# Decoder kernel: longer lags in two layers, projections written out with their norm, and output projection and ternary weights in one block

**Trace summary.** One profiled execution on the slowest core, in us unless ns is written; L12 is line 12 of the kernel. 1 busy time (PEld: TensorE's weight loads), 2 busy tenths in 40 slices (PEclk: granted clock), 3 DMA queues, 4 the chain that ended last, 5 costly groups with the idle time before them and its releaser, 6 DMA issues. The chain is left out here.

```text
span 5851.1 us, 81350 instructions
## 1 busy us (share of the span) xinstructions
PE 4834.2 (83%) x24371; PEld 3106.2 (53%) x24457; DVE 3811.5 (65%) x6395; ACT 2880.8 (49%) x5213; POOL 2115.0 (36%) x2664
## 2 busy tenths in 40 slices
PE   6788836999758999989999999999998665888857
PEld 3556623555435666666666666666666332444423
DVE  5677654322247877777787777777776245888757
ACT  5555352111025655555565565565565214777633
POOL 3455501020225545545545445545544053000100
PEclk8899977999878999999999999999999788999989
DMA  2111014244431111121111111111110034111110
GB/s 63 30 30 29 2 40 170 71 154 154 153 112 57 38 54 41 43 65 47 45 54 41 54 54 47 45 49 44 45 54 23 25 126 152 54 54 54 42 63 25
DMA packets 355941, 365.91 MB, mean 63 GB/s; under 512 B 100528, under 2 KB 253616, under 8 KB 354320
## 3 DMA queue, kind: packets, MB, share of 16 engines
q1 hardware_dynamic: 335856, 286.73, 16.5%
q0 software_dynamic: 19744, 74.99, 3.7%
HBM read 264.76 MB, written 96.86 MB: 62 GB/s over the span
## 5 line engine op out<-in xcount | busy, mean ns | idle before, releaser
L1915 POOL TENSOR_TENSOR delta_rule_suffix<-delta_rule_suffix,delta_rule_prefix 128x256 f32<-128x256 f32 x448 | 498.3, 1112 | 1093.6 <-ACT delta_rule_prefix L2011 844.3
L2292 PE MATMUL delta_rule_level<-delta_rule_qk_second,delta_rule_k_first 128*128 128x128 f32 x3072 | 449.3, 292 | 111.6 <-DVE delta_rule_L_small L2103 105.9
L2292 PEld LDWEIGHTS delta_rule_level<-delta_rule_qk_second,delta_rule_k_first 128*128 128x128 f32 x3072 | 401.6, 202 | 165.1 <-DVE delta_rule_qk_second L2114 116.3
L2268 PE MATMUL delta_rule_proj<-delta_rule_hT,delta_rule_w_qkv 128*128 128x512 f32 x1024 | 466.6, 599 | 0.0
L311 POOL TENSOR_TENSOR scan_hc<-scan_hs,scan_c_rows 128x512 f32<-128x512 f32 x256 | 334.7, 1313 | 283.8 <-DVE scan_hs L478 266.1
L478 DVE TENSOR_TENSOR_SCAN scan_hs<-scan_decay,scan_inp 128x512 f32<-128x512 f32 x256 | 308.3, 1215 | 196.3 <-PE scan_inp L540 92.2
L2114 DVE TENSOR_TENSOR delta_rule_qk_second<-delta_rule_qk,delta_rule_prefix 128x512 f32<-128x512 f32 x448 | 370.8, 828 | 47.9 <-issue 12.7
L2172 DVE TENSOR_TENSOR delta_rule_prefix<-delta_rule_prefix 128x256 f32<-128x256 f32 x448 | 304.6, 680 | 114.8 <-PE delta_rule_level L2280 58.4
L2119 DVE SCALAR_TENSOR_TENSOR delta_rule_qk<-delta_rule_proj,delta_rule_conv_w,delta_rule_qk 128x511 f32<-128x511 f32 (+2 forms) x384 | 287.3, 748 | 124.4 <-ACT delta_rule_qk L1990 104.3
L1906 POOL TENSOR_TENSOR delta_rule_k_first<-delta_rule_qk,delta_rule_suffix 128x256 f32<-128x256 f32 x384 | 304.4, 793 | 139.2 <-PE delta_rule_level L2280 93.6
L2784 DVE TENSOR_REDUCE attend_top<-attend_scores 128x1 f32<-128x512 f32 x512 | 327.1, 680 | 42.2 <-DMA delta_rule_inv_beta<-beta_dram 42.2
(11 more groups left out here) (472 smaller groups left out, 11298.7 us busy)
## 6 DMA issues: line engine op xcount, KB each, us to landing
parts_dram<-qkv_parts POOLq DMA_DIRECT2D x64, 512.0 KB, 10.5
moe_w_d<-in_w_down SPq DMA_DIRECT2D x39, 512.0 KB, 4.4
scan_c_rows<-bc_dram SPq DMA_DIRECT2D x64, 256.0 KB, 3.5
delta_rule_w_qkv<-in_kda_wq SPq DMA_DIRECT2D x64, 256.0 KB
delta_rule_w_qkv<-in_kda_wk SPq DMA_DIRECT2D x64, 256.0 KB
delta_rule_w_qkv<-in_kda_wv SPq DMA_DIRECT2D x64, 256.0 KB
delta_rule_inv_beta<-beta_dram SPq DMA_DIRECT2D x64, 256.0 KB, 4.1
delta_rule_w_o<-in_kda_wo SPq DMA_DIRECT2D x64, 256.0 KB, 5.1
```

The costliest lines, as they stand in the source:

```text
L1915: pool.tensor_tensor(first, first, whole_second, ALU.mult).then_inc(suffix_done, 1)
L2268: last = pe.matmul(to, w_qkv[p][:, i, k, :], hT[:, b % 2, k, :], start=(k == 0), stop=(k == DT - 1))
L2292: last = pe.matmul(level_ps[(i + 1) % 2][:, c, :], left, qk_second[:, i % 2, :, c * CHUNK // 2:(c + 1) * CHUNK // 2], start=True, stop=True)
```

**Old kernel.**

| what | before |
|---|---|
| median of 3 runs | 5854.55 us (5823.76 to 5856.55) |
| the profiled execution's own time | 5852.71 us |
| its span | 5851.1 us |
| TensorE matmul, busy | 4834.2 us (83%) |
| TensorE weight load, busy | 3106.2 us (53%) |
| VectorE, busy | 3811.5 us (65%) |
| ScalarE, busy | 2880.8 us (49%) |
| GpSimd, busy | 2115.0 us (36%) |
| mean granted clock of TensorE | 0.928 of full speed |
| stores of `parts_dram` | 64 of 512 KB each |

**Computes.**

```python
x = x + selective_scan(_layernorm(x), ...)     # conv, softplus, scan over 512 steps, 16 states, 512 channels
x = x + smooth_quant_expert(_layernorm(x), ...)  # two int8-style linears per batch with a silu gate between
x = x + mixture_of_experts(_layernorm(x), ...)
x = x + delta_rule(_layernorm(x), ...)
# cross attention, 32 heads of 16, context 512 x 256
q = (x @ Wq).reshape(b, n, 32, 16)
k, v = jnp.split(ctx @ Wkv, 2, axis=-1)
q = apply_axial_rope(q, pos_map); k = apply_axial_rope(k, ctx_pos_map)
w = jax.nn.softmax(einsum('bqhd,bkhd->bhqk', q, k) * 0.25, axis=-1)
x = x + einsum('bhqk,bkhd->bqhd', w, v).reshape(b, n, 512) @ Wout + bout
# BitLinear, hidden 1408: activations rounded to 8 bits a row, weights to -1, 0, 1
scale = 1.0 / clip(mean(abs(w)), 1e-05); wq = clip(round(w * scale), -1, 1) / scale
x = x + bitlinear(silu(bitlinear(h, w1)) * bitlinear(h, w2), w3)
```

**Change tried.** In the scan the sum over states lags three units in place of two, and the transposes of `du` come ten slots after their projection in place of eight. In the smooth-quantised layer the work of a job is spread over four rounds of slots in place of three. The norm, the rotary tables and the projections of the attention become one block without loops; each part of q and k is stored once, so that 6 stores a batch stand in place of 16. The attention loads queries with three DMAs for each head from SyncE and keys with three from GpSimd. The output projection and the making of the ternary weights become one block. `ternary_ffn` is the old code in a function of its own.

```diff
@@ scan
+    SUM_LAG = 3
-        ROWS_AT, TURN_AT, CONV_AT, DT_AT, BC_AT, COLS_AT, Z_AT, Z_STEP, DU_LAG = 1, 3, 9, 18, 20, 22, 24, 6, 8
+        ROWS_AT, TURN_AT, CONV_AT, DT_AT, BC_AT, COLS_AT, Z_AT, Z_STEP, DU_LAG = 1, 3, 9, 18, 20, 22, 24, 6, 10
-                        if j == Z_AT + Z_STEP * k + DU_LAG - 2:
+                        if j == Z_AT + Z_STEP * k + 6:
-                    if u >= 2:
-                        gather(*divmod(u - 2, UNITS))
-                    if n == RING + 2 and u > STATE:
+                    if u >= SUM_LAG:
+                        gather(*divmod(u - SUM_LAG, UNITS))
+                    if n == SUM_LAG + 4 and u > STATE:
                         turn_y(b * DT + k - 1)
@@ smooth-quantised layer
-            OUT_SLOT, SILU_SLOT, ACT_SLOT, STATS_SLOT, SCALE_SLOT = 2, 4, 6, 6, 7
+            XMAX_SLOT, WMAX_SLOT, ROOT_SLOT, INVERSE_SLOT, SCALE_SLOT = 0, 1, 2, 3, 4
+            LAST_SLOT, SPREAD_SLOT, ACROSS_SLOT, PRODUCT_SLOT, OUT_SLOT, SILU_SLOT, ACT_SLOT = 1, 2, 3, 4, 5, 7, 9
+            def later(stage):
+                return lambda slot, i: stage(SLOTS + slot, i)
-                        else:
-                            dve.wait_ge(rounded_done, m + 1)
...
+                        elif q > 0:
+                            take_rounded(i, q - 1)
...
-                            if q > 0:
-                                turn_back(i, q - 1)
+                            if q > 1:
+                                turn_back(i, q - 2)
...
-                    pipeline(scales, quantize, output)
+                    pipeline(scales, quantize, output, later(output))
@@ projections
-            layer_norm(nc, g, "xattn", hT)
-            rotary_tables(nc, g, cos, sin)
-            project_qkv(nc, g, hT, v_tiles, cos, sin)
+        project_qkv(nc, g, v_tiles)
...
-                        for w in range(2):
-                            for at, pair in enumerate(PART_PAIRS):
-                                pool.dma_start(g["parts_dram"][w, at, bass.ds(2 * bb + half, 1)].rearrange("o c p s -> p (o c) s"),
-                                               parts[:, half, w, pair[w], :, :]).then_inc(parts_stored, 16)
+                        for w in range(2):
+                            for part in range(PARTS):
+                                pool.dma_start(g["parts_dram"][w, part, b].rearrange("c p s -> p c s"),
+                                               parts[:, b % 2, w, part, :, :]).then_inc(parts_stored[b % 2], 16)
...
+                measure(0)
+                make_angles()
+                for t in range(AHEAD):
+                    normalize(t)
+                dve.wait_ge(tables_made, 1)
+                for t in range(NT):
+                    b, i = divmod(t, TPB)
+                    for w in range(2):
+                        rotate(t, w)
+                    if t > 0:
+                        for w in range(2):
+                            split(t - 1, w)
+                    if i == 0 and b + 1 < B:
+                        measure(b + 1)
+                    if t + AHEAD < NT:
+                        normalize(t + AHEAD)
@@ attention: SyncE, then GpSimd
-                        for stack, source in ((q_stack, q_dram), (k_stack, k_dram)):
-                            sp.dma_start(stack[:, s, :], source[:, bass.ds(n, 1), at, :].rearrange(
-                                "e o d s -> (e o) d s")).then_inc(stack_loaded[s], 16)
+                        for a in range(PARTS):
+                            lo, hi, width = repeat(a)
+                            sp.dma_start(q_stack[lo:hi, s, :], q_dram[a:a + 1, bass.ds(n, 1), at, :].rearrange(
+                                "e o d s -> (e o) d s").to_broadcast([width, X_DIM, S])).then_inc(queries_loaded[s], 16)
+                def load_keys(n, j):
+                    s = j % RING
+                    at = slice(head(j) * X_DIM, (head(j) + 1) * X_DIM)
+                    pool.wait_ge(scores_done, TPB * (n * H + j + 1))
+                    for a in range(PARTS):
+                        lo, hi, width = repeat(a)
+                        pool.dma_start(k_stack[lo:hi, s, :], k_dram[0:width, bass.ds(n, 1), at, :].rearrange(
+                            "e o d s -> (e o) d s")).then_inc(keys_loaded[s], 16)
@@ output projection, with the ternary weights: ScalarE, TensorE, VectorE
+                share(0)
+                share(1)
+                magnitude(0)
+                share(2)
+                round_weights(0)
+                magnitude(1)
+                root(0)
+                share(3)
+                round_weights(1)
+                root(1)
+                magnitude(2)
+                root(2)
+                round_weights(2)
+                root(3)
...
+                for b in range(B):
+                    out(b, 0)
+                    out(b, 1)
+                    if 2 <= b + 1 < B:
+                        turn(b + 1)
+                    if b != 2:
+                        add_up(min(b, 2))
+                    out(b, 2)
+                    out(b, 3)
...
+                for b in range(B):
+                    add(b, 0)
+                    add(b, 1)
+                    if 2 <= b + 1 < B:
+                        divide(b + 1)
+                    if b != 2:
+                        mean(min(b, 2))
+                    add(b, 2)
+                    add(b, 3)
+                    measure(b)
+                    if 0 < b < 3:
+                        clip(b - 1)
+                    if b == 2:
+                        normalize(0)
+                        normalize(1)
+                    elif b == 3:
+                        normalize(2)
+                normalize(B - 1)
+                clip(2)
```

More of the change, by code:

```diff
@@ L681, in output @@
                             last.then_inc(spread_done, 1)
-                    pipeline(scales, scales, output)
+                    pipeline(scales, scales, output, later(output))
                 @block.vector
@@ L757, in output @@
                             dve.tensor_tensor(actT[:, b], silu[:, p], up[:, p], ALU.mult).then_inc(act_ready, 1)
-                    pipeline(stats, quantize, output)
+                    pipeline(stats, quantize, output, later(output))
                 @block.scalar
@@ L822, in output @@
                             act.activation(silu[:, p], gate[:, p], ACT.Silu).then_inc(silu_done, 1)
-                    pipeline(scale, quantize, output)
+                    pipeline(scale, quantize, output, later(output))
                 @block.tensor
@@ L2401 @@
 PARTS = 3
-PART_PAIRS = [(a, b) for a in range(PARTS) for b in range(PARTS) if a + b < 2 * PARTS - 2]
+PAIRS = PARTS * PARTS - 1
 FREQUENCIES = [10000.0 ** (-i / HALF) for i in range(HALF)]
@@ L2433, in rotary_tables @@
         quarter = sc.sb("quarter", [P, NT, AXES, HALF])
[L2434 to L2475, removed]
+        cos = sc.sb("cos", [P, NT, ANGLES])
+        sin = sc.sb("sin", [P, NT, ANGLES])
         wq = sc.sb("wq", [P, DT, D])
         wkv = sc.sb("wkv", [P, CT, 2 * D])
-        h_tile = sc.sb("h_tile", [P, 2, DT, P])
-        ctx_tile = sc.sb("ctx_tile", [P, 2, CT, P])
+        ctx = sc.sb("ctx", [P, 2, CT, S])
         products = sc.sb("products", [P, 2, 4, D // 2])
@@ L2498, in project_qkv @@
         parts_done = sc.sem("parts_done")
-        parts_stored = sc.sem("parts_stored")
+        parts_stored = [sc.sem(f"parts_stored{j}") for j in range(2)]
         SCALES = (float(X_DIM) ** -0.5, 1.0)
@@ L2509, in _ @@
                 sp.dma_start(wkv[:], g["wkv"].rearrange("(k p) n -> p k n", p=P)).then_inc(w_loaded, 16)
[L2510 to L2515, removed]
+                for b in range(B):
+                    if b >= 2:
+                        sp.wait_ge(qkv_done, 2 + TPB * (b - 1))
+                    sp.dma_start(ctx[:, b % 2, :, :], g["ctx_T"][b].rearrange("(k p) t -> p k t", p=P)).then_inc(ctx_loaded[b % 2], 16)
@@ new lines, in _ @@
+                for t in range(AHEAD):
+                    turn_h(t)
+                pe.wait_ge(w_loaded, 32)
+                project(0)
+                for t in range(NT):
+                    if t + 1 < NT:
+                        project(t + 1)
+                    for w in range(2):
+                        pe.wait_ge(rotated_done, 4 + 2 * t + w + 1)
+                        if t > 0:
+                            pe.wait_ge(rest_done, 2 * (t - 1) + w + 1)
+                        for k in range(DT):
+                            last = pe.transpose(turned_ps[w][:, k, :], rotated[:, w, k * P:(k + 1) * P], g["ident"][:])
+                        last.then_inc(turned, 1)
+                    if t + AHEAD < NT:
+                        turn_h(t + AHEAD)
@@ new lines, in measure @@
+                def measure(b):
+                    at = slice(b * TPB, (b + 1) * TPB)
+                    for t in range(b * TPB, (b + 1) * TPB):
+                        dve.bn_stats(stats[:, t, :], g["x"][:, t, :])
+                    dve.drain()
```

(100 more changed lines are left out.)

853 lines of the change are left out of this document (420 added, 433 removed).

**Forecast.** It named no single bound for the kernel: waits between engines, with projection tiles bound by TensorE. Gains of 73, 28, 35 and 22 us, attention nothing, sum to 158, giving 5697; forecast 5700 us, range 5645 to 5765.

**Outcome.** Change in run time: -3.0%.

The kernel after took 5674.61 us (median of 4 runs, 5659.17 to 5688.01); the kernel before, run beside it, 5855.55 us. The ratio is 0.9702, with a 95% interval of 0.9663 to 0.9740: 3.0% faster. The profiled execution took 5684.37 us, span 5682.7 us (before: 5852.71 and 5851.1), at a mean granted clock of 0.936 (before 0.928).

The account below looks back on a forecast made before the run.

Parts of the forecast that it names:

- The start of the projections: Norm and projections: normalising one batch first while weights load brings the first rotation about 35 us earlier.
- The sum of this stage: Norm and projections: start, buffer wait, stores and transposes together were forecast to give net 73 us.
- The wait for the third batch's buffer: Projections: ScalarE's 27.8 us wait for the third batch's buffer goes entirely, as its 16 stores become 6.
- The fewer stores: End of projections: of 39.8 us between last copy and attention, about 18 go with ten stores.
- The tiles stay bound by TensorE; four more transposes in each give back some 8 us: Projection tiles: TensorE remains the limit, and four more transposes per tile cost some 8 us of the gain.
- The scan: Scan: a lag of three units hides half of TensorE's 54 us wait for GpSimd's product, limited to 22 us.
- the later part: Scan: its later part was said to be already full, holding the scan's gain to 22 us.
- The smooth-quantised layer: TensorE's 84 us wait for rounded rows and ScalarE's 51 us for smoothing overlap; one more round is paid: 35 us.
- The output projection and ternary weights: Last addition into x to quantised layer, 51.5 us: side work moves under the matmuls, net 28 us.
- the price under the matmuls: Output projection: VectorE's clips between additions stall TensorE's two output buffers by about 9 us.
- The attention: Attention: heads wait between TensorE and ScalarE, not for loads, so six loads a head instead of two cost nothing.
- the rival that GpSimd's issuing of keys would slow the heads: Attention: key loads cost over 1.3 us a head, eating the gain, near 5875 us; chance of any slower result 0.03.

**Why the prediction was near, and where its steps missed.**

The kernel is 3.0% faster because TensorE stands idle less, 858.5 us of the span in place of 1016.9, and the time comes from three stages: the norm and the projections of the attention gave 96.2 us of the 168.4 between the two spans, the scan 46.5, the smooth-quantised layer 28.2. The output projection gave 11.0, the attention took 9.5. The forecast was 5700 us, from a sum of 158; the median measured was 5674.61. The two spans differ by 168.4 us and the medians (5855.55 and 5674.61) by 180.9. The sum was near partly by luck, because its misses had both signs: 24.5 us too little in the scan and 23 in the projections, against 17 too much in the output projection, 9.5 in the attention and 7 in the smooth-quantised layer.

**The start of the projections, forecast 35 us earlier, right within 5 us.** From the first statistics to the first rotation: 51.9 us before, 21.2 after, 30.7 less. The forecast took the norm of one batch first and the weight loads meanwhile, and so it is: the weights' first load is issued 0.5 us after the first statistics, before 33.5 us after them. No run took the start apart.

**The sum of this stage, forecast 73 us: its terms give more.** The start (35), the buffer wait (27.8), the fewer stores (18) and the transposes (8) add up to 88.8 us; the forecast took 16 off without a reason. Measured were 96.2.

**The wait for the third batch's buffer, forecast to go because 16 stores become 6: it went, but the fewer stores were not needed for it.** ScalarE's wait of 27.8 us is gone, but it also stays away with 16 stores in the new kernel. The old kernel with one semaphore for each half of the buffer, and all its stores, took 255.7 us for this stage in place of 280.8. What the forecast had wrong is the cause it named, and it did not see the one that was enough by itself: the old wait for the third batch's half was a count of 32 stores on one semaphore, so it asked for the second batch's stores too, when only the first batch's 16 had to be out. The last of those 32 was issued at 4783.4 us, and ScalarE went on at 4786.8. Whether six stores under the old semaphore would have ended the wait was not run; it would probably have shortened it. The transfers ran at 288 GB/s there, so six of 512 KB take some 11 us from 4756 on, where ScalarE stood ready at 4759: as an estimate from these rows, 8 us of wait or a little more would be left of the 27.8. The Trainium skill, "DMA: Bandwidth & Descriptors", section "Why a DMA increments its semaphore by 16 and not by 1", asks for "One semaphore per in-flight slot, not one per stream", there so that a wait can't pass too early; here the same rule is worth 25.1 us of the stage, as a wait that ends too late.

**The fewer stores, forecast 18 us at the end: right there, and as much again was missed.** From ScalarE's last copy to the table load of the attention there are 22.0 us, before 39.8: 17.8 less. With 16 stores a batch put back into the new kernel the stage took 28.3 us longer, 16 of them at the end and 14 among the tiles (the attention's first maximum then follows the table load 2 us sooner). The 14 stand behind GpSimd: it takes 0.75 us to issue one store, 12 us for a batch's 16, and the splitting of the next tile stands behind them, for which VectorE then waits 21.7 us in place of 2.1. The DMAs' own traffic also grew, and no run parts the two.

**"The tiles stay bound by TensorE; four more transposes in each give back some 8 us": they were not bound by it.** TensorE was busy 128.1 of 184 us there before and waited 40.1 us for ScalarE's copy of the tile of h, which stood behind other copies in ScalarE's queue; 22.8 of them were the buffer wait passed on. The new block has no such wait over 1.9 us, and TensorE is busy 124.3 of 134 us (VectorE 124.5), so only now do the two fill it. The stretch is 49.7 us shorter where the forecast's terms had 36, and its net 20. The clock was another too: granted 0.73 to 0.89 after 4720 us before, 1.00 and 0.96 after. Of the stage's 96.2 us, the start is 30.7, the semaphores 25.1, the fewer stores 28.3; the other 12 (order of the queues, clock) were not split by a run, and the three were measured in different surroundings.

**The scan, forecast 22 us: it gave 46.5, by a term left out.** The forecast let the sum's longer lag (three units) hide half of one wait of TensorE, and put the later transposes of `du` at nothing. With the sum's lag alone the scan is 13.6 us shorter, so the term that was priced was too high; with the lag of `du` alone it is 20.7 shorter, with both 46.5. Nor was the later part full: from 440 to 640 us TensorE was busy 184.2 of 200 us before and 199.3 after. The sum's lag removes nearly all of TensorE's wait for GpSimd's product (64.1 us to 3.8), but TensorE then waits for the inputs of the `du` transposes (14.6 to 33.6 us) and ScalarE still 42 us for the transposes. With both lags longer TensorE's wait for the product is 5.3 us and ScalarE's for the transposes 11.2. Why the two together give 12 us more than their sum is read from these waits, and not shown by a run of its own.

**The smooth-quantised layer, forecast 35 us: 28.2.** Both waits it named fell, and the size was 7 us off. TensorE's wait for rounded rows fell from 84.2 to 50.2 us and ScalarE's for the smoothing from 51.4 to 24.4; they overlap. That the work spread over four rounds is the cause was not tested: no run took this stage apart.

**The output projection and ternary weights, forecast 28 us: 11.0.** What stays behind the last addition is 14.7 us, forecast 14. The term that was too small is the price under the matmuls: forecast 9 us, measured 27.6 (first to last addition 58.1 us before, 85.7 after). TensorE waits 9.2 us for the magnitude of the second ternary weight, which ScalarE hasn't made yet, in the middle of a batch's matmuls, then waits 4.4 and 7.8 us for VectorE. The granted clock was 1.00 ahead of the first wait, 0.74 over the 20 us that hold it, and 0.91 and 0.81 behind, and the matmuls behind the three waits took 5.7 us longer than at 1.00 (15.93, 14.67 and 10.08 us for 13.98, 13.98 and 7.03). With the sum of that weight, two small matmuls, moved behind the batch the stage took 11.9 us less. The forecast had looked at VectorE alone, whose part, 12.2 us, it had nearly right; ScalarE's wait and the clock it had left out.

**The attention, forecast unchanged: loads cost nothing, right; yet 9.5 us slower.** With two loads a head in the new kernel it took 639.1 us, with six 639.6: the rival that GpSimd's issuing of keys would slow the heads (over 1.3 us for each of 128 heads; that is 166 us and gives 5863, and the 5875 us it named need 1.4) is out. GpSimd issues three loads in 1.8 us and a head takes 4.87. The 9.5 us come at the very end. GpSimd adds the bias to 16 tiles in 19.7 us without a gap, in both kernels; one of VectorE's small copies of sums, 0.16 us alone, took 9.09 us and ended when the last addition did. Before, four of these copies fell into the same train and none took over 0.68 us. Without the additions the attention took 630.8 us. But the new attention with the additions, in three other variants of the kernel, had a longest copy of 4.26 us and took 631.7 to 632.3 us; with 16 stores put back it had one of 9.11 and took 639.1; and the old attention, in the kernel with a semaphore for each half, had one of 4.37 and took 631.1. So these 9 us are no price of the new loads. They depend on where the copies fall in the train of additions; what decides whether a copy is held for 0.5, 4.3 or 9.1 us is open.

**What to carry to other kernels.**

Count a semaphore per buffer half, not per stream: a wait whose count includes the next half's transfers lasts until they too have landed, and the profile shows it only as a wait for a DMA. When two lags feed the same engines' queues, price them together; a wait that one lag removes can come back at the work of the other, and each alone (13.6 and 20.7 us) says little of both (46.5). When side work is moved under matmuls, look at each small matmul of it in TensorE's queue and ask whether its input is ready at that place, since everything behind it waits too.

**What the runs showed of the hardware.**

A VectorE copy can be shut out by a train of GpSimd additions and not only by one. Timeline after, VectorE:

```profile
5343.59 0.45 DVE L2913 COPY xattn_sums<-attend_head_sums 128x4 f32<-128x4 f32 x1
...
5348.46 0.49 DVE L2913 COPY xattn_sums<-attend_head_sums 128x4 f32<-128x4 f32 x1
...
5353.33 9.09 DVE L2913 COPY xattn_sums<-attend_head_sums 128x4 f32<-128x4 f32 x1
```

GpSimd after:

```profile
5342.74 19.66 POOL L2835 TENSOR_TENSOR main_x_rows<-main_x_rows,attend_bout 128x512 f32<-128x512 f32 x16
```

The train ends at 5362.40 us and the copy at 5362.42. An addition starts every 1.23 us (19.66 over 16), so the copy waited through some seven of them. In another run of the new attention the copy of 4.26 us also ended with the train, to 0.02 us. The Trainium skill, "SBUF — State Buffer", section "Who interferes with whom", says that a VectorE copy in a mode with two ports and a GpSimd instruction lock each other out of a shared pair of ports, and that the one that comes second is blocked for the whole of the other's instruction. The first two copies, 0.45 and 0.49 us, agree with it; the third waited for more than one instruction, and there the measurement decides. No row shows in which mode this copy ran.

Issuing costs GpSimd 0.75 us for each of these 512 KB stores and 0.60 us for each key load (229.3 us over 384), and its arithmetic waits meanwhile; whether this is hidden depends on what stands behind it: some 14 us among the tiles of the projections, nothing that shows in the attention.

In the kernel before GpSimd also stood still 16.1 us ahead of the second batch's last store, and 15.2 us ahead of the fourth batch's last two, with no release that the profile shows. The first pause can have cost little, as the transfers went on at 288 GB/s, and 16 stores of 512 KB at that rate take 29 us, which is the time from 4756 to the end of ScalarE's wait but for 2 us. With a semaphore for each half the same 32 stores, the two batches 36.7 us apart in both kernels, went out without a pause. What made the pause is open.
